# A decoder layer on one core: one block in place of five, self-attention spread over three row tiles, value and output weights joined

### What does this kernel compute?

```python
def _layernorm(x, axis=-1, eps=1e-05): ...

# x (1, 2048, 256); ctx (1, 1601, 256); 16 heads in the cross-attention; 16 experts of width 1024
def _L0_attn_ref(x, Wq, bq, Wk, bk, Wv, bv, Wo, bo):
    q = jnp.einsum('bsd,ed->bse', x, Wq) + bq
    k = jnp.einsum('bsd,ed->bse', x, Wk) + bk
    v = jnp.einsum('bsd,ed->bse', x, Wv) + bv
    qk = jnp.einsum('bsd,btd->bst', q, k)
    theta = BASE_THETA + K_DOP * jax.nn.sigmoid(qk) + K_NOR * jnp.tanh(qk) + K_SERO * jax.nn.relu(qk)
    attn = jax.nn.softmax(theta, axis=-1)
    out = jnp.einsum('bst,btd->bsd', attn, v)
    return jnp.einsum('bsd,ed->bse', out, Wo) + bo
...
x = _layernorm(x + _L0_attn_ref(x, ...))            # one head of width 256
x = _layernorm(x + _L0_xattn_ref(x, ctx, ctx, mask, ...))   # 16 heads of width 16, 1601 masked keys
x = _layernorm(x + _L0_ffn_ref(x, ...))             # 16 experts pick 256 rows each, plus a shared one
```

### What does the change do?

- All stages stand in one block; each engine goes from one stage into the next without meeting the others, and semaphores carry the order where buffers are shared.
- `Wv` is turned on TensorE and multiplied with `Wo` once (`w_vo`), the bias likewise; the value rows come from `xT` and `w_vo` directly, and the `vT` products are gone. The value rows are made between the first score tiles.
- The self-attention is written out instead of looped. In step u TensorE takes the scores of tile u, the first transposes of tile u-1 and most of the value products of tile u-2. GpSimd takes the low part of the first group of transposes instead of the second, and it writes the normed rows, which VectorE did twice before.
- The first queries of the cross-attention are projected beside tiles 8 and 9, the first 7 chunks of its ring run beside the last self-attention tiles, the first maxima are split on GpSimd before the last query split, and the later query projections start at ring entry 12 instead of 5.
- The rows of the cross-attention's output are transposed in part before its last ring entry, and two pieces of the shared expert run in front of the last of them. The loads for the first expert wait for the last value product.

The core of the diff:

```diff
-        groups += v_block(0) + v_block(1)
-        groups += width_groups("k")
-        for b in range(NB):
-            if b >= 1 and b + 1 < NB:
-                groups += v_block(b + 1)
-            groups += [("vo", j, j * P, D) for j in range(QT * b, QT * (b + 1))]
+        groups += [("turn_wv", 0, 0, BLK)]
+        groups += width_groups("k", range(1))
+        groups += [("join_wvo", 0, 0, BLK), ("bias_vo", 0, 0, D)]
+        groups += width_groups("k", range(1, KD))
+        V_ROWS = len(groups)
+        groups += [("vo", j, j * P, D) for j in range(NT)]
...
+                if kind == "turn_wv":
+                    pe.wait_ge(s.consts, 2)
+                    for k in range(KD):
+                        for h in range(KD):
+                            mm = pe.transpose(pj[n % 4][:, h * D + k * P:h * D + (k + 1) * P], w["v"][:, k, h * P:(h + 1) * P], s.ident[:, :])
+                    mm.then_inc(ready, 1)
+                    continue
+                if kind == "join_wvo":
+                    pe.wait_ge(taken, groups.index(("turn_wv", 0, 0, BLK)) + 1)
+                    for m in range(KD):
+                        for h in range(KD):
+                            mm = pe.matmul(pj[n % 4][:, m * D:(m + 1) * D], w_v_rows[:, h, m * P:(m + 1) * P], s.w_out[:, h, :],
+                                           start=(h == 0), stop=(h == KD - 1))
+                    mm.then_inc(ready, 1)
+                    continue
+                if kind == "bias_vo":
...
+        def value_rows_on_tensor(pe, rows):
+            if rows.start == 0:
+                pe.wait_ge(taken, groups.index(("join_wvo", 0, 0, BLK)) + 1)
+            for j in rows:
+                n = V_ROWS + j
+                pe.wait_ge(taken, n - 3)
+                for k in range(KD):
+                    mm = pe.matmul(pj[n % 4][:, 0:D], xT[:, k, j * P:(j + 1) * P], w_vo[:, k, :], start=(k == 0), stop=(k == KD - 1))
+                mm.then_inc(ready, 1)
...
-                if (kind, halves) in (("q", 0), ("vT", 1)):
+            for n, (kind, i, a, cols) in enumerate(groups[0:V_ROWS]):
+                if (kind, halves) in (("q", 0), ("k", 1)):
...
+            for u in range(NT + 3):
+                low_part(u - 1)
+                take_q(u + 1)
+                norm(u - 2)
...
-            def value_tile(t, scores_between=None):
-
-                turn_probs(t, 0)
-                if scores_between is not None:
-                    score_half(scores_between, 1)
-                for g in range(1, 4):
-                    turn_probs(t, g)
-                    add_values(t, g - 1)
-                add_values(t, 3)
...
-            with pe.Fori(2, NT) as t:
-                score_half(t, 0)
-                value_tile(t - 1, t)
-                turn_x1(t - 2)
...
+            value_rows(pe, range(0, 4))
+            for u in range(NT + 2):
+                score_half(u, 0)
+                if u < 2:
+                    value_rows(pe, range(8 * u + 4, 8 * u + 8))
+                if u == 1:
+                    pe.wait_ge(s.products_taken, s.all_products)
+                turn_probs(u - 2, 3)
+                add_values(u - 2, 1)
+                turn_x1(u - 4)
+                add_values(u - 2, 2)
+                add_values(u - 2, 3)
+                if u in (CQ_AT, CQ_AT + 1):
+                    first_queries(u - CQ_AT)
+                if u == NT:
+                    s.head.on_tensor(pe, 3)
+                turn_probs(u - 1, 0)
+                turn_probs(u - 1, 1)
+                score_half(u, 1)
+                if u == 0:
+                    value_rows(pe, range(8, 12))
+                if u == NT:
+                    s.head.on_tensor(pe, 1)
+                turn_probs(u - 1, 2)
+                add_values(u - 1, 0)
+                if u == NT:
+                    s.head.on_tensor(pe, 1)
             turn_x1(NT - 2)
+            s.head.on_tensor(pe, 2)
             turn_x1(NT - 1)
...
+            for u in range(NT + 1):
+                tanh_half(u, 0)
+                tanh_full(u, 0)
+                if u < 2:
+                    value_rows(act, range(8 * u + 4, 8 * u + 8))
+                if u in (CQ_AT, CQ_AT + 1):
+                    half = u - CQ_AT
+                    act.wait_ge(cq_made, half + 1)
+                    act.activation(cq_part[:, 0, half, :].bitcast(F32R), rows_ps[:, :], ACT.Identity,
+                                   bias=s.b_cq_sb[:, half:half + 1]).then_inc(cq_high, 1)
+                exp(u - 1, 0)
+                high_part(u - 1, 0)
+                exp(u - 1, 1)
+                high_part(u - 1, 1)
+                tanh_half(u, 1)
+                tanh_full(u, 1)
+                if u == 0:
+                    value_rows(act, range(8, 12))
+                high_part(u - 1, 2)
+                high_part(u - 1, 3)
+                if u == NT:
+                    stack_keys(act, s, 1, s.k_stacked_others)
+                take_x1(u - 3)
...
+            for u in range(NT + 2):
+                if u == 1:
+                    value_rows(dve, range(12, 16))
+                tanh_sum(u, 0)
+                z_stats(u - 2)
+                add_relu(u, 0)
+                if u == 0:
+                    value_rows(dve, range(4, 8))
+                low_part(u - 1, 1)
+                if u == NT:
+                    s.head.on_vector(dve, 1)
+                maximum(u, 0)
+                tanh_sum(u, 1)
+                low_part(u - 1, 2)
+                add_relu(u, 1)
+                if u == 0:
+                    value_rows(dve, range(8, 12))
+                if u == NT:
+                    s.head.on_vector(dve, 1)
+                low_part(u - 1, 3)
+                maximum(u, 1)
+                exp_shift(u)
+                if u in (CQ_AT, CQ_AT + 1):
+                    half = u - CQ_AT
+                    dve.wait_ge(cq_high, half + 1)
+                    dve.scalar_tensor_tensor(out=cq_part[:, 1, half, :].bitcast(F32R), in0=rows_ps[:, :],
+                                             scalar=s.b_cq_sb[:, half:half + 1], in1=cq_part[:, 0, half, :],
+                                             op0=ALU.add, op1=ALU.subtract).then_inc(cq_split, 1)
+                if u == NT - 1:
+                    s.head.on_vector(dve, 3)
+                if u == NT:
+                    s.head.on_vector(dve, 1)
+                z_tile(u - 1)
...
-        PROJECT_FROM = 5
+        PROJECT_FROM = 12
...
+        class Head:
+            tensor_done = 0
+            vector_done = 0
+
+            def on_tensor(self, pe, count):
+                if self.tensor_done == 0:
+                    pe.wait_ge(s.first_stacked, 16 * (2 * len(Q_PARTS) + 2))
+                    pe.wait_ge(s.scores_free, 2 * NT)
+                for entry in first[self.tensor_done:self.tensor_done + count]:
+                    tensor_ring(pe)[1](entry)
+                self.tensor_done += count
+
+            def on_vector(self, dve, count):
+                for entry in first[self.vector_done:self.vector_done + count]:
+                    vector_ring(dve)[0](entry)
+                self.vector_done += count
...
-            for it in range(4):
+            for n, half in ((1, 0), (1, 1), (2, 0), (2, 1), (3, 0)):
+                split_queries(n, half)
+            split_maxima(0)
+            split_queries(3, 1)
+            for it in range(1, 4):
...
+            pe.wait_ge(s.probs_low, 3 * NT)
+            pe.wait_ge(s.z_made, NT)
+            pe.wait_ge(s.rows_taken, NT)
             pieces = 0
-            for k, entry in enumerate(first):
-                if entry == ("chunk", NCH):
-                    pe.wait_ge(first_stacked, 16 * 2 * len(Q_PARTS))
-                ring(entry)
+            for k in range(s.head.tensor_done, len(first)):
+                ring(first[k])
...
+            for n in range(3):
+                s.turn_x2(pe, n)
             ring(last[0])
...
+            pe.wait_ge(s.r_loaded, 64)
+            pe.wait_ge(x2T_taken, QT // 2)
+            s.shared_beside(pe, 8)
             for n in range(EARLY_OUT // 2, NT // 2):
-                pe.wait_ge(s.x2_made, 2 * n + 2)
-                turn_x2(n)
-
-        @block.scalar
-        def _(act):
+                turn_x2(pe, n)
...
+def in_turn(nc, *stages):
+
+    by_engine = list(zip(*stages))
+    with nc.Block() as block:
+        @block.sync
+        def _(sp):
+            for stage in by_engine[0]:
+                stage(sp)
...
+        in_turn(nc, projections, first, cross, outputs, experts)
```

More of the change, by code:

```diff
@@ L470, in _ @@
-            take_q(0)
[L471 to L485, removed]
+                link(norm_scale(pool, link, norm_consts(s, 1), mv[:, t % 2, 1:2], scale[:, 0:1], scale[:, 1:2]))
@@ L598, in _ @@
-            exps(0)
-            tile_beside(1)
-            with act.Fori(2, NT) as t:
-                tile_beside(t)
-                take_x1(t - 2)
-            act.wait_ge(k_stacked, K_STACKED)
-            act.wait_ge(probs_ready, 2 * NT)
```

(64 more changed lines are left out.)

652 lines of the change are left out of this document (348 added, 304 removed).

### Where does the old version spend its time?

The page is one execution under the profiler, slowest core; times in us unless marked ns, Lnnn a source line. Parts: engine busy times, 40 slices in busy tenths (PEclk is TensorE's granted clock), DMA queues, the critical chain, the costliest instruction groups (busy, mean ns, idle before and its releaser), DMA issues. The chain is left out here.

```text
span 1397.1 us, 26506 instructions
## 1 busy us (share of the span) xinstructions
PE 1285.9 (92%) x9830; PEld 841.5 (60%) x9830; DVE 1047.6 (75%) x1708; ACT 864.2 (62%) x1659; POOL 259.3 (19%) x417
## 2 busy tenths in 40 slices
PE   8979999996879999999999999997889999999991
PEld 4458888885334444444444444444256999999991
DVE  3336877875969999999999999734753788888873
ACT  1435656553158888888888888763224666666650
POOL 1212322322100020000000000012235133333323
PEclk9999999998879999999999999997999999999995
DMA  6342000001915330000000000004002666666634
GB/s 215 124 60 25 0 0 0 0 0 46 161 39 64 47 47 2 2 2 2 2 3 2 2 2 2 2 16 181 4 15 63 230 208 210 211 211 210 209 88 128
DMA packets 36872, 99.01 MB, mean 71 GB/s; under 512 B 7228, under 2 KB 20472, under 8 KB 30392
## 3 DMA queue, kind: packets, MB, share of 16 engines
q1 hardware_dynamic: 29648, 85.80, 20.6%
q0 software_dynamic: 6144, 8.65, 3.5%
q10 hardware_dynamic: 1000, 3.45, 1.9%
HBM read 79.52 MB, written 18.12 MB: 70 GB/s over the span
## 5 line engine op out<-in xcount | busy, mean ns | idle before, releaser
L1065 DVE TENSOR_REDUCE chunk_max<-a_ps 128x2 f32<-128x800 f32 (+1 forms) x512 | 479.4, 987 | 48.1 <-PE a_ps L914 41.3
L1052 ACT ACTIVATE xprobs<-e_ps 128x512 f32<-128x512 f32 (+1 forms) x832 | 451.2, 596 | 102.4 <-PE e_ps L989 97.0
L974 PE MATMUL o_ps<-xprobs,cv 128*32 128x256 f32 (+1 forms) x3328 | 267.4, 393 | 4.8 <-ACT xout_sb L1040 4.2
L914 PE MATMUL a_ps<-k_stack,q_stack_later 50*128 50x400 f32 (+1 forms) x768 | 157.5, 396 | 0.0
L989 PE MATMUL e_ps<-q_stack_later,k_stack 52*128 52x512 f32 (+1 forms) x624 | 144.9, 444 | 0.0
L974 PEld LDWEIGHTS o_ps<-xprobs,cv 128*32 128x32 f32 (+1 forms) x3328 | 65.7, 108 | 121.4 <-issue 65.8
L89 PE MATMUL y<-v,probsT 128*128 128x256 f32 x768 | 108.0, 290 | 17.4 <-POOL probsT L436 9.7
L914 PEld LDWEIGHTS a_ps<-k_stack,q_stack_later 50*128 50x128 f32 x768 | 73.2, 183 | 80.0 <-issue 34.6
L89 PE MATMUL gu_ps<-xgT,w_parts_gate 128*128 128x256 f32 x768 | 114.1, 285 | 3.3 <-DVE e_product L1767 2.3
L89 PE MATMUL gu_ps<-xgT,w_parts_up 128*128 128x256 f32 x768 | 113.7, 284 | 0.0
L89 PEld LDWEIGHTS y<-v,probsT 128*128 128x128 f32 x768 | 95.7, 190 | 24.4 <-POOL probsT L436 13.3
(11 more groups left out here) (234 smaller groups left out, 1827.8 us busy)
## 6 DMA issues: line engine op xcount, KB each, us to landing
w_raw_gate<-in_wg SPq DMA_DIRECT2D x16, 1024.0 KB, 5.2
w_raw_up<-in_wu SPq DMA_DIRECT2D x16, 1024.0 KB, 4.8
w_raw_down<-in_wd SPq DMA_DIRECT2D x16, 1024.0 KB, 4.9
q_stack_later<-q_parts SPq DMA_DIRECT2D x18, 256.0 KB, 11.1
k_parts<-v SPq DMA_DIRECT2D x2, 1602.0 KB, 6.0
k_stack<-k_parts SPq DMA_DIRECT2D x6, 400.5 KB
k_stack<-k_parts ACTq DMA_DIRECT2D x6, 400.5 KB
xT<-in_xT SPq DMA_DIRECT2D x1, 2048.0 KB, 9.4
```

Source lines behind the costliest of these rows:

```text
L914: mm = pe.matmul(a_ps[place["chunk", c] % 2][:, BLK * ab:BLK * ab + b - a], s.q_stack[n][rows, p, qt * P:(qt + 1) * P], s.k_stack[p // 4][ ...
L974: mm = pe.matmul(o_ps[VW * h:VW * (h + 1), at], s.cv[0:rows, j, G * g + h, :], probs[0:rows, (it * STEPS + j) % 2, h, at], start=(j == 0 a ...
L1052: act.activation(probs[0:rows, (it * STEPS + j) % 2, h, :], e_ps[at % 3][0:rows, :], ACT.Exp).then_inc(exp_done, 1)
L1065: dve.tensor_reduce(chunk_max[:, it % 2, 2 * pair:2 * pair + 2, qt, quarter], a_ps[at % 2][:, :].rearrange("p (a n) -> p a n", a=2)[:, :, ...
```

### What were the times without the change?

| what | us |
|---|---|
| median of 3 runs (lowest to highest) | 1408.46 (1405.0 to 1409.37) |
| the profiled execution: its time, its span | 1398.94, 1397.1 |
| PE busy / PEld busy | 1285.9 (92%) / 841.5 (60%) |
| DVE busy / ACT busy / POOL busy | 1047.6 (75%) / 864.2 (62%) / 259.3 (19%) |
| projections on PE | 6 to 87 |
| self-attention on PE, first scores to last transpose | 89.89 to 343.98 |
| first exponentials of the cross-attention on ACT follow e_ps at | 395.02 |
| last value product of the cross-attention ends | about 948 |
| router and experts, then the last norm without PE | 970 to 1380, 1380 to 1397 |

### Faster or slower?

Change in run time: -3.1%.

The changed kernel took 1363.14 us (median of 4 runs, 1360.57 to 1366.06), the kernel before 1406.73 us (median of 4, 1404.56 to 1409.37). The ratio is 0.969 with a 95% interval of 0.9662 to 0.9718, so the change takes 43.6 us by the medians. The two profiled executions differ by 38.9 us (1397.1 and 1358.2 us of span): the one of the kernel before, at 1398.94 us, was faster than its four timed runs.

What follows compares the result with a forecast made beforehand. TensorE, busy 92% of the span, was taken to bound the kernel, so removed work and idle time pay. The terms 14 + 10 + 11 + 5 + 8 = 48 us gave 1360 us, range 1342 to 1384 us.

Steps and rivals of the forecast that it cites:

- five terms: Start 14, self-attention 10, border to the cross-attention 11, wait for split maxima 5, behind the cross-attention 8 us; sum 48 us.
- start: Start of the kernel: about 14 us of w_v matmuls vanish, added work and stalls offset by filled waits; net 14 us.
- tiles: Self-attention: of 1.1 us of waits a tile, the three-tile order saves 0.7 us over fourteen tiles, 10 us.
- border: Border to the cross-attention: seven early chunks and no barrier give 11 us; shorter split-maxima wait and half clock, 5 us.
- cross-attention's middle: Cross-attention's middle, with the experts two thirds of the span: keeps its work and should keep its time.
- keys' split: At the start: the keys' split on VectorE, with the k products behind it, may stall TensorE some 3 us.
- The end: Behind the cross-attention: gaps of 3.52 and 3.97 us and half-clock matmuls between them give 8 us.
- The way to a slower kernel: Self-attention: VectorE, blocked on value products, delays tanh sums and exps 4 us in 16 tiles; about 1424 us; slower 0.03.

### Why was the prediction right?

The forecast was 1360 us (1342 to 1384), measured were 1363.14 us, a ratio of 0.969 (0.9662 to 0.9718). The sum was right to 3 us, and so was the reason behind it: TensorE bounds the kernel, and the change pays by the matmuls it removes and the waits it fills. But three of the five terms were off in size (start, tiles, border), and it was luck that the start's miss (6.8 us too little) made up for about half of the other two (8.1 and 6.0 us too much). The cross-attention's middle lost another 2.5 us. The gain forecast was 48 us; measured were 43.6 us by the medians and 38.9 us in the traces.

**The main cause.** TensorE bounds the kernel, and the change took 38.9 us off it, in the first third and at the borders, not in the cross-attention's middle and the experts: its busy time fell by 22.2 us (1285.9 to 1263.7) and its idle time by 16.7 us. The largest single part is the order over three tiles in the self-attention. With that order taken back to two tiles, and GpSimd back on the second group of transposes, the kernel took 1370.12 us where the same kernel with three tiles took 1348.34 us (both with the two misplaced instructions moved, of which more below), 23 us by the ratios and 22.6 us by the profiled spans. The other parts, by undoing or doing one alone: value rows between the scores instead of ahead of them 6 us, barriers between stages 9 us, joint value weights alone 7.6 us, the early chunks of the cross-attention 2 to 4 us; against them stand 11 to 13 us that the change lost by that misplaced pair of instructions beside two tiles. They were not all taken from the same kernel and overlap (the three-tile order also shortens the first tiles, as the value rows do), so they are not to be added up.

**The start, forecast 14 us: 20.8 us.** The work was right: 13.8 us of value products went, 3.0 us came. The keys' split stalled nothing, where 3 us had been set aside. And the waits of the first tiles shrank from 8.8 to 2.2 us, and with them the half clock behind them: in the kernel before, 12 score matmuls behind the wait of 3.33 us took 5.19 us where they take 3.02 us at full clock. The forecast counted the waits' own time only. It also had the 2.89 us ahead of the first scores filled by the value rows. They went another way: with all sixteen value rows put ahead of the scores again, the scores still started without a wait, since GpSimd now splits the first query tile at 53.42 us, while the keys are projected; with the barriers put back they did not wait either (TensorE waited 2.0 us ahead of the value rows instead). What the rows between the scores fill are the two waits behind the first tile (1.92 and 3.24 us in that run). The Trainium skill, page "TensorE: Matmul & The Clock Gate", section "What's actually happening", says that idle time lets the gate pass only half of the pulses until work has gone on for a while; this case agrees, with the granted clock at 0.89 from 87 to 118 us before and 1.00 in the same work after (60 to 92.4 us).

**The self-attention's tiles, forecast 10 us: 1.9 us of the timeline, and this is the step that failed.** The gain a tile was near, 0.91 us (14.85 to 13.94) against a forecast of 0.7, but by the waits it is 0.5 us (1.09 to 0.60): TensorE now waits 0.6 us a tile for the exps, which the forecast had end just before they are needed. The other 0.4 us are matmuls that follow one another without a wait between them. What the forecast did not see were the first queries of the cross-attention, projected beside tiles 8 and 9. Steps 8 to 10 took 54.6 us instead of three times 13.94, 12.8 us more, for 3.6 us of matmuls. In the kernel before the same matmuls stood in the last tile and cost 5.1 us there (3.60 us and a wait of 1.53 us behind them). So the trace adds up: the tiles gained 13.8 us from the third on, the queries cost 12.8 us beside tiles 8 and 9 and no longer cost 5.1 us in the last tile, and the early chunks beside the last tiles brought 2.0 us of matmuls and 2.4 us of waits, in sum 1.7 us. ScalarE took the projected queries ahead of the exp on which the next transposes wait, and VectorE split them at the end of its step, behind which TensorE waited 2.12 us twice for the shared PSUM bank. With these two instructions moved within their steps, the kernel took 1348.34 us, a ratio of 0.960 (0.9562 to 0.9637) instead of 0.969, and the three steps took 43.6 us.

**The border to the cross-attention, forecast 11 + 5 us: 10 us.** The chain of norm, transpose and copy stayed: behind the last value product TensorE ran two chunks and then waited 5.97 us for the normed rows. The early chunks pay little, 2.7 us by the ratios when they are left out, since VectorE takes their maxima just where the last tile's rows need it: in the rows below it takes one first and begins the sums for the last rows 1.6 us behind their value product (which ended at 316.03 us), where it began 0.03 us behind it before the change. Timeline of DVE after the change:

```profile
316.71 0.99 DVE L1194 TENSOR_REDUCE chunk_max<-a_ps 128x2 f32<-128x800 f32 x1 [3.68 <-PE a_ps L1042]
317.62 0.15 DVE L740 TENSOR_TENSOR r_sum<-row_sums 128x1 f32<-128x1 f32 x1
```

And the barrier there was worth 1.0 us (its idle time when it was put back), not the 3.8 us of the trace before. The maxima did come sooner, by 5.8 us: from the last chunk ahead of the wait to the first exp product it took 10.6 us before (7.7 of them idle) and 4.8 us after. But most of the half clock stayed. Before, the granted clock was 0.50 from the end of the 5.54 us wait at 390 us on, and full at 406.7 us, 16.7 us later; after, it was half for 13.6 us. The stretches of both kernels from the first exp product on (busy us by engine, PEclk, DMA share, GB/s), before first:

```profile
395.00:407.00 12.00, 11.98 (x68) 5.36 (x72) 7.57 (x8) 6.53 (x13) 0.00 (x0) 0.53 0.00 0
```

```profile
362.20:375.80 13.60, 13.54 (x74) 5.95 (x76) 8.56 (x9) 7.60 (x14) 0.00 (x0) 0.51 0.01 1
```

The granted clock is 0.53 and 0.51 there, with TensorE busy throughout: over a third less idle time (7.7 to 4.8 us) left nearly the same aftermath. The cross-attention's middle came out 2.5 us slower. Two new waits for transfers of maxima (0.8 and 0.3 us) are 1.1 us of it, and the longer stretch at half clock (13.6 against 12.0 us) is another part.

**The end, forecast 8 us: 8.7 us.** Right in reason, and near in size: 3.52 and 3.97 us of waits became 0.81 and 1.57, and the matmuls between them ran at full clock for the most part. Up to the first expert 6.9 us are gained (130.8 to 123.8 us from the last value product on). The other 1.7 us came in the experts, which the change leaves as they are: before, TensorE waited 2.31 us there for a product of VectorE and went on at a granted clock of 0.65 for some 5 us; after, it waited 1.37 us and kept the full clock.

**The way to a slower kernel** that the forecast named, VectorE blocked on a tile's value product, is in the trace, but nearly free. Waits of all engines after the change, 130 to 300 us:

```profile
DVE activations L743 <- PE y L89: 23.7, 11, 4.8
...
PE turned L558 <- ACT probs L650: 8.6, 10, 1.9
```

VectorE waits up to 4.8 us for a value product (in the steps with the first queries; up to 1.6 us in undisturbed tiles), yet TensorE's own wait is 0.6 us in an undisturbed tile: the third tile gives it work in between.

**The page's shares** said little: TensorE's busy share went from 92% to 93% while 22 us of its busy time went away. The Trainium skill, page "Perfetto Trace Analysis", section "Optimization Strategy", advises to interleave regimes with different limits and to look for the gaps on the limiting engine; the value rows between the first scores are such a case, with 6 us by the ratios when they are put ahead of the scores again.

What stays open: the ratios have intervals of 4 to 10 us, and the spans scatter by some us with the length of the half-clock stretches, so the smaller parts (early chunks, value rows) are known only roughly; and the 22.6 us of the three-tile order were measured with the first queries earlier and the row norms on GpSimd, not against the kernel before itself, whose two-tile loop took 14.85 us a tile where the one of that run took 14.46. The early split of the first query tile was not undone alone either.

### What carries over to other kernels?

When one engine bounds a loop, give it the work of a tile two steps back to fill the waits, and choose the helpers' split of the work together with that order: a split made for three tiles cost 1.2 us a tile (15.63 against 14.46) in a two-tile order. An instruction added to a few steps of a tight in-order schedule must be placed on each engine behind the one on which the limiting engine waits: here one misplaced pair in two of sixteen steps cost 11 to 13 us, at least as much as the barriers of the whole program (9 us). Split the first tile of a stage early, while the stage before still runs. Count a wait with what follows it at half clock, and don't reckon the length of the half clock from that of the wait (behind the same wait of about 5.96 us it lasted 12 us in one kernel and 20 us in another). And before a difference of two spans is put down to an edit, see at which point of the work it arises.

### What did the runs show of the hardware?

- The length of the half-clock stretch did not follow that of the wait. Behind the same wait of about 5.96 us for the last rows of the self-attention the granted clock was 0.50 for 12 us in the changed kernel and for 20 us with the value rows ahead of the scores. A wait of 1.49 us one tile earlier was followed by full clock in the first and by half clock in the second; the rows of both, the changed kernel's first:

```profile
308.68 0.66 PE L558 MATMUL turned<-ident,probs 128*128 128x128 f32 x4 [1.49 <-ACT probs L650]
309.09 1.62 PE L89 MATMUL y<-v,probsT 128*128 128x256 f32 x12
```

```profile
314.34 1.12 PE L558 MATMUL turned<-ident,probs 128*128 128x128 f32 x4 [1.49 <-ACT probs L646]
315.11 2.91 PE L89 MATMUL y<-v,probsT 128*128 128x256 f32 x12
```

- Waits of 0.60 us in every tile left the granted clock at 1.00 (235 to 290 us).
- GpSimd took 1.23 us for the normed rows of one tile (128x256) where VectorE took 0.41 us at the last tile of the kernel before. Inside the loop that is hidden; at the last tile it stands on the chain. It is 0.8 us of what lies between the last value product and the transposes of its rows, which grew from 4.4 to 6.8 us; the other 1.6 us are VectorE's, with the maximum of an early chunk. The row of the changed kernel's timeline:

```profile
321.54 1.23 POOL L511 TENSOR_SCALAR activations<-activations,mv,scale 128x256 f32<-128x256 f32 x1
```

- A barrier between two stages, put back into the changed kernel, cost TensorE 0.9 to 3.5 us of idle time, 7.4 us for four.
